# Edge masks made in place over long stretches, preparation begun at the score products, the sort's sums spread over six blocks

## The chip, the cores and the metric

The kernel runs on one core of a Trainium2 chip. The metric is device time in microseconds (us) of one execution, from the first to the last instruction with what lies around it. PE is the TensorE matmul, PEld its weight load, DVE VectorE, ACT ScalarE, POOL GpSimd and SP the engine that issues most DMAs.

## The reference, cut to what matters

A waveform of 2 x 4096 frames of 80 samples becomes 2 x 4096 tokens of 256 features (projection, layer norm, GELU). An attention with 16 heads of width 16 follows, and a mixture of low-rank experts. Only the attention matters here. Queries serve as keys too, and each token falls into one of 64 buckets per head:

```python
bits = (proj >= 0).astype(jnp.int32)
buckets = jnp.einsum('bshn,n->bsh', bits, 2 ** jnp.arange(NH, dtype=jnp.int32))
...
scores = jnp.einsum('bhsd,bhtd->bhst', q, q) / jnp.sqrt(jnp.float32(E))
same = (b_hs[:, :, :, None] == b_hs[:, :, None, :]).astype(scores.dtype)
coeff = NB - 2 + same
attn = jax.nn.softmax(scores * coeff, axis=-1)
out = jnp.einsum('bhst,bhtd->bhsd', attn, v)
```

So a score is multiplied by 63 where query and key share a bucket, and by 62 elsewhere. The kernel sorts the tokens of each head by bucket, and then most buckets lie within one run of neighbours.

## The kernel before, in words

**Loop.** 32 heads (2 batches x 16) are taken in 16 pairs. A head has 8 blocks (`CHUNKS`) of 512 queries, so a pair has 16 blocks, called b0 to b15 below (`g` in the code). A block has 8 steps (`n` counts the 128 steps of a pair); a step treats 4 key tiles of 128 keys against the 512 queries, in two units of two tiles (`u = 2n`, `2n + 1`).

**A step.** PE makes the score products of a unit (`fill`, L887, two matmuls) two steps ahead of their use, into one of three PSUM slots; a slot is free when ACT has taken the exponential (L743, one per unit) of the unit three earlier. Then PE multiplies the exponentials with the values (`values`, L898). In odd steps the first unit holds one tile of the block's own keys: DVE has made a coefficient row in the step before (`coefficient`, L1296) and multiplies half of the unit in PSUM (`own_scores`, L1304) before ACT may take it. After a block, DVE copies the sums (L1308), PE folds them (L906, in step 1 of the next block) and DVE divides (L1314, L1318).

**The preparation of the next block (`Prep`).** Keys and queries of a block carry, in partitions 64 to 127, one-hot rows that add the bucket's share to a score for the buckets cut by the block's edges. For each of the seven other stretches of 512 keys, DVE compares the codes with the bucket at the left or right edge into a small tile `mask` (`edge`, L1245) and multiplies that with the turned payload into `keys` (L1252). The own 512 keys get one comparison (L1256); the queries get one mask and one product for each edge (L1245, L1266), a shift (L1271) and a product (L1276). These pieces are handed out one step at a time (`pieces`); the first waits until ACT has taken all exponentials of the block before (`exp_done`). PE may not start a block before `prep_ready`, and its first product falls two steps before the block's start.

**The sort of the next pair.** DVE turns bucket codes into one-hot rows (`hot`, L1177, 8 x 512 columns, b2), makes running sums (`count`, L1185 and a copy of the last column L1188, 8 x 512, b3), and multiplies them with the one-hot rows (`mask_counts`, L1197, 8 x 512, b4). PE makes ranks from them in steps 51 to 54 (`rank_starts`, `ranks`). POOL scatters 32 payload tiles per head by rank (L636) and gathers 32 result tiles (L645), with one indirect DMA each. SP turns the scattered payload for the next head (`turn_payload`, at c == 3).

**Order.** Each engine runs its instructions in the order written; SP issues the query loads of the next block (L540 to L545) when ACT has finished the block before, so the rows of L540 mark the starts of blocks.

Of the kernel before, what the change touches and what calls it, by code (L numbers as in the profile page):

```python
# [57 lines left out]
SCATTERS = 4  # L58
HALF_RANK = 2048.0
# [31 lines left out]
def audio_tower(nc, x_t, w_tok, gamma, beta, wq_t, bq, wv_t, bv, hyper, hyper_b, base_w_t, base_b, lora_a, lora_b,  # L91
# [12 lines left out]
    with ExitStack() as ctx:  # L104
# [262 lines left out]
        MASKS = [2 + (c > 0) + (c < CHUNKS - 1) + CHUNKS - 1 for c in range(CHUNKS)]  # L367
# [37 lines left out]
        def _(sp):  # L405
# [146 lines left out]
            load_queries(0, 0)  # L552
            with sp.Fori(0, PAIRS) as pair:
                for g in range(PAIR_CHUNKS):
                    odd, c = g // CHUNKS, g % CHUNKS
                    h = pair * 2 + odd
                    sp.wait_ge(exp_done, pair * UNITS + (g * CHUNK_UNITS + 4))
                    if c < CHUNKS - 1:
                        load_queries(odd, c + 1, (lambda: sp.wait_ge(rank_psum, pair + 1)) if g == 1 else None)
                    else:  # L560
                        load_queries(1 - odd, 0)
                        key_base(0, turned_pay[:, 1 - odd, :], key_base_in[0])
# [12 lines left out]
                    if g == 1:  # L575
                        load_codes((pair * 2 + 2) & (ALL_HEADS - 1))
# [198 lines left out]
        def _(pe):  # L775
# [90 lines left out]
            def ranks(nth, first, last):  # L866

                if first == 0:
                    pe.wait_ge(starts_ready, nth + 1)
                    pe.wait_ge(counts_masked, nth * CHUNKS + CHUNKS)  # L870
# [107 lines left out]
        def _(dve):  # L978
# [193 lines left out]
            def hot(nth, k):  # L1172

                cols = slice(k * BANK, (k + 1) * BANK)
                if k == 0:
                    dve.wait_ge(codes_in, nth * 32 + 32)
                dve.tensor_scalar(hots[:, cols], hots[:, cols], bucket_col[:, 0:1], None, ALU.is_equal).then_inc(hot_made, 1)  # L1177

            def count(nth, k):

                cols = slice(k * BANK, (k + 1) * BANK)
                dve.wait_ge(hot_made, nth * CHUNKS + (k + 1))
# [11 lines left out]
            def mask_counts(nth, k):  # L1194
                cols = slice(k * BANK, (k + 1) * BANK)
                dve.wait_ge(counted, nth * CHUNKS + (k + 1))
# [19 lines left out]
            class Prep:  # L1216

                def __init__(self, pair, g):
# [3 lines left out]
                    self.base = MASKS_BEFORE[g]  # L1222

                def made(self, ins):
                    ins.then_inc(mask_made, 1)
                    self.n += 1
                    dve.wait_ge(mask_made, self.pair * PAIR_MASKS + (self.base + self.n))

                def begin(self, ahead):

                    if ahead is not None:
                        dve.wait_ge(exp_done, ahead)
# [9 lines left out]
                def edge(self, where, cols):  # L1242

                    m = mask[up, self.n % 2, :]
                    self.made(dve.tensor_scalar(m, codes[up, self.odd, cols], bounds[up, self.odd, where, self.c:self.c + 1], eye_sb[up, SHIFT:SHIFT + 1],  # L1245
                                                ALU.is_equal, ALU.max))
                    return m

                def other_keys(self, k):
                    cols = slice(k * BANK, (k + 1) * BANK)  # L1250
                    m = self.edge(LEFT if k < self.c else RIGHT, cols)
                    dve.tensor_tensor(keys[up, self.par, cols], m, turned_pay[up, self.odd, cols], ALU.mult)  # L1252

                def own_keys(self):
                    cols = slice(self.c * BANK, (self.c + 1) * BANK)
                    self.made(dve.tensor_scalar(keys[up, self.par, cols], codes[up, self.odd, cols], bucket_col[up, 0:1], GAIN, ALU.is_equal, ALU.mult))  # L1256

                def loaded(self):
# [4 lines left out]
                def edge_queries(self, where):  # L1263
                    m = self.edge(where, slice(self.c * BANK, (self.c + 1) * BANK))
                    to = queries[up, self.par, where, :]
                    dve.tensor_tensor(to, to, m, ALU.mult)  # L1266

                def own_queries(self):
                    cols = slice(self.c * BANK, (self.c + 1) * BANK)
                    to = queries[up, self.par, OWN, :]  # L1270
                    self.made(dve.tensor_scalar(to, codes[up, self.odd, cols], bucket_col[up, 0:1], NEAR, ALU.is_equal, ALU.subtract))  # L1271
                    nth = self.pair * CHUNKS + self.g // 2
                    dve.wait_ge(base_in[self.par], nth * 32 + 32)
                    if self.c < 2:
                        dve.wait_ge(key_base_in[self.par], (self.pair * 2 + self.odd) * 48 + 48)
                    dve.tensor_tensor(to, to, nu_b[up, self.par, :], ALU.mult).then_inc(prep_ready, 1)  # L1276
                    assert self.n == MASKS[self.c]

                def pieces(self, ahead):

                    others = [k for k in range(CHUNKS) if k != self.c]
                    edges = [w for w, there in ((LEFT, self.c > 0), (RIGHT, self.c < CHUNKS - 1)) if there]
# [203 lines left out]
```

## Time and profile before

| | us |
|---|---|
| median of three runs (lowest, highest) | 5674.23 (5667.1, 5680.59) |
| the profiled execution, its time | 5664.33 |
| its span | 5662.5 |
| PE busy | 5012.6 (89%) |
| DVE busy | 4257.2 (75%) |
| ACT busy | 4032.9 (71%) |
| POOL busy | 2277.2 (40%) |

A group's line gives line, engine, operation, output and inputs, shape and count; then busy time and mean ns of one; then the idle time of the engine just before and what ended it. In a timeline the columns are start, duration, and in brackets the idle time before with its releaser. The mean granted TensorE clock is 0.933 of 2.4 GHz over the span.

### The profile page before, as it was taken

To read this page: it belongs to the slowest core of one execution; us is meant where nothing else is said; L and a number is where in the kernel's file an instruction comes from. 1 tells how busy PE (TensorE), PEld (TensorE's weight loads), DVE (VectorE), ACT (ScalarE), POOL (GpSimd) and SP (SyncE) were. 2 spreads that over 40 slices of the span, in tenths; PEclk is the share of its full clock that TensorE was granted. 3 is DMA by queue.
4 is the path that set the end of the run, shared out by engine and by line. 5 is a ranking of instruction groups with operands and counts; after the bars stand their busy time and mean duration, and the time that the engine had idled before them with its cause. 6 is when DMAs were issued, how large, how long until landed. Compare 5 with 4: busy or idle time off the path is not lost.

```text
span 5662.5 us, 99529 instructions
## 1 busy us (share of the span) xinstructions
PE 5012.6 (89%) x29906; PEld 1611.2 (28%) x29906; DVE 4257.2 (75%) x10040; ACT 4032.9 (71%) x4291; POOL 2277.2 (40%) x2346
## 2 busy tenths in 40 slices
PE   6772599999999999999999989898989898999599
PEld 4441122222222222222222222222222222222266
DVE  5554587878787878787888888888888888878433
ACT  2221487888888788878887878787878787878411
POOL 2210344453535353535353626253544444444211
PEclk8775799999999999999999999999999999999787
DMA  5775433333434343333343334333333333333100
GB/s 72 83 81 63 76 66 70 57 72 60 73 63 73 61 73 63 65 67 68 62 73 60 72 59 74 61 68 67 69 62 71 62 65 64 65 70 60 38 26 33
DMA packets 1020012, 366.18 MB, mean 65 GB/s; under 512 B 872487, under 2 KB 990306, under 8 KB 1008738
## 3 DMA queue, kind: packets, MB, share of 16 engines
q1 hardware_dynamic: 952900, 316.28, 33.4%
q0 software_dynamic: 66560, 43.12, 4.2%
q8 instruction: 275, 4.51, 0.4%
q14 instruction: 277, 2.27, 0.1%
HBM read 127.63 MB, written 86.52 MB: 38 GB/s over the span
## 4 chain that ended last, share of the span: by engine, by line
PE 45%; DVE 25%; issue 15%; ACT 7%; DMA 3%; SPq 3%; POOL 1%; DVEq 1%; ACTq 0%; POOLq 0%
PE psum L898 19%; PE psum L887 19%; DVE mask L1245 8%; ACT work L743 6%; DVE psum L1304 4%; DVE counts L1185 3%; DVE coeff L1296 2%; PE psum L906 2%; SPq L428 2%; DMA pay_rows<-turned_pay 2%; DVE hots L1177 1%; PE psum L968 1%; PE psum L962 1%; DMA code_rows<-keys 1%; DVE keys L1252 1%
## 5 line engine op out<-in xcount | busy, mean ns | idle before, releaser
L743 ACT ACTIVATE work<-psum 128x1024 f32<-128x1024 f32 x4096 | 3853.0, 1037 | 873.5 <-DVE psum L1304 675.5
L887 PE MATMUL psum<-queries,keys 128*128 128x512 f16 x8192 | 2265.3, 388 | 345.7 <-ACT work L743 198.2
L898 PE MATMUL psum<-work,v_op 128*32 128x512 f32 x16384 | 2221.8, 615 | 0.2 <-ACT work L743 0.2
L887 PEld LDWEIGHTS psum<-queries,keys 128*128 128x128 f16 x8192 | 609.0, 101 | 2607.0 <-ACT work L743 2126.8
L1245 DVE TENSOR_SCALAR mask<-codes,bounds,eye_sb 64x512 f16<-64x512 f16 x2248 | 982.9, 437 | 389.9 <-ACT work L743 308.1
L636 POOL DMA_INDIRECT pay_sorted<-payload,rank_put x1056 | 1046.0, 991 | 322.1 <-issue 322.1
L645 POOL DMA_INDIRECT att_tok<-att_sorted,rank_get x1024 | 1008.9, 985 | 307.3 <-issue 307.1
L1304 DVE SCALAR_TENSOR_TENSOR psum<-psum,coeff 128x512 f32<-128x512 f32 x1024 | 714.9, 698 | 171.4 <-PE psum L887 150.2
L1252 DVE TENSOR_TENSOR keys<-mask,turned_pay 64x512 f16<-64x512 f16 x1799 | 761.3, 423 | 61.3
L898 PEld LDWEIGHTS psum<-work,v_op 128*32 128x32 f32 x16384 | 325.4, 109 | 888.3 <-issue 676.2
L625 POOL TENSOR_TENSOR payload<-side_cols,one 128x64 f16<-128x64 f16 x33 | 12.1, 368 | 1402.3 <-DMA payload<-pay_rows 1273.3
L1296 DVE TENSOR_SCALAR coeff<-codes,key_code 128x512 f16<-128x512 f16 x1024 | 382.6, 374 | 47.2 <-issue 32.2
L632 POOL TENSOR_TENSOR pace<-pace 1x1 f32<-1x1 f32 x65 | 13.5, 208 | 692.6 <-DVE rank_put L1206 389.0
L906 PEld LDWEIGHTS psum<-fold,sums 128*128 128x128 f32 x2048 | 280.0, 199 | 41.3 <-issue 3.8
L906 PE MATMUL psum<-fold,sums 128*128 128x32 f32 x2048 | 259.1, 272 | 0.8 <-DVE sums L1308 0.8
L606 POOL TENSOR_TENSOR rstd<-var_e,neg_half 128x4 f32<-128x4 f32 x48 | 48.7, 1015 | 503.6 <-DVE var_e L995 503.6
L1308 DVE COPY sums<-psum 128x512 f32<-128x512 f32 x256 | 176.5, 690 | 43.2 <-PE psum L898 29.5
L1266 DVE TENSOR_TENSOR queries<-queries,mask 64x512 f16<-64x512 f16 x449 | 190.8, 425 | 15.3
L1185 DVE TENSOR_TENSOR_SCAN counts<-hots,carry,one 128x512 f16<-128x512 f16 x136 | 182.9, 1344 | 3.7
L710 ACT ACTIVATE turned_pay<-work 128x1024 f16<-128x1024 f32 x16 | 16.9, 1056 | 212.3 <-DVE work L1043 212.3
L1276 DVE TENSOR_TENSOR queries<-queries,nu_b 64x512 f16<-64x512 f16 x257 | 108.7, 423 | 14.0 <-DVE queries L1271 0.2
L799 PE MATMUL psum<-work,codes 128*128 128x512 f32 x128 | 89.6, 864 | 24.8 <-ACT work L701 24.8
(145 smaller groups left out, 2295.5 us busy)
## 6 DMA issues: line engine op xcount, KB each, us to landing
queries<-turned_pay SPq DMA_DIRECT2D x514, 96.0 KB
payload<-pay_rows SPq DMA_DIRECT2D x34, 1024.0 KB, 6.8
codes<-side_rows SPq DMA_DIRECT2D x33, 1024.0 KB, 4.7
pay_rows<-turned_pay SPq DMA_DIRECT2D x64, 512.0 KB, 11.9
hots<-code_rows SPq DMA_DIRECT2D x34, 512.0 KB
pay_sorted<-payload,rank_put POOLq DMA_INDIRECT x1056
keys<-turned_pay SPq DMA_DIRECT2D x65, 256.0 KB
keys<-turned_pay SPq DMA_DIRECT2D x130, 128.0 KB
```

The lines of the kernel that those rows point to most:

```text
L636: pool.indirect_dma_start(pay_sorted, bass.IndirectOffsetOnAxis(rank_put[:, odd, t:t + 1], 0), payload[:, t, :].bitcast(UINT16), None).the ...
L645: pool.indirect_dma_start(att_tok[:, t, :], None, att_sorted, bass.IndirectOffsetOnAxis(rank_get[:, odd, t:t + 1], 0)).then_inc(gathered[t ...
L743: act.activation(work[:, n % P_SLOTS, half * UNIT:(half + 1) * UNIT], x_slot[SLOT_OF[u]], ACT.Exp, scale=FAR * SCORE).then_inc(exp_done, 1)
L887: mm = pe.matmul(x_slot[SLOT_OF[u]][:, j * BANK:(j + 1) * BANK], keys[:, c % 2, t * P:(t + 1) * P], queries[:, c % 2, side(c, t), :], star ...
L898: mm = pe.matmul(acc[c % 2][32 * j:32 * (j + 1), :], v_op[:, odd, t, :], work[:, n % P_SLOTS, j * BANK:(j + 1) * BANK], start=(step == 0), ...
L906: mm = pe.matmul(acc[par][:, i * 32:(i + 1) * 32], sums[:, i * P:(i + 1) * P], fold[:, :], start=True, stop=True)
L1185: dve.tensor_tensor_scan(counts[:, cols], hots[:, cols], one32[:, 0:1].broadcast_to((P, BANK)), carry[:, min(k, 1):min(k, 1) + 1], ALU.add ...
L1245: self.made(dve.tensor_scalar(m, codes[up, self.odd, cols], bounds[up, self.odd, where, self.c:self.c + 1], eye_sb[up, SHIFT:SHIFT + 1], A ...
L1252: dve.tensor_tensor(keys[up, self.par, cols], m, turned_pay[up, self.odd, cols], ALU.mult)
L1266: dve.tensor_tensor(to, to, m, ALU.mult)
L1296: dve.tensor_scalar(coeff[:, n // 2 % 2, :], codes[:, odd, c * BANK:(c + 1) * BANK], key_code[:, odd, t:t + 1], FAR, ALU.is_equal, ALU.add ...
L1304: dve.scalar_tensor_tensor(x, x, 1.0 / FAR, coeff[:, n // 2 % 2, :], ALU.mult, ALU.mult).then_inc(diag_done, 1)
```

## The change

- `Prep`: the edge masks over the keys go directly into `keys`, in one stretch up to the end of the own keys (LEFT) and one behind it (RIGHT), over all 4096 keys; two products of 2048 columns in place follow; the own 512 keys are written over that later. Both query masks go to their own half of `mask` and one product covers both edges.
- The preparation, and the SP loads of queries, no longer wait for the exponentials (`exp_done`) but for score products (`filled`).
- The one-hot rows and the masked sums of the sort are made in 4 pieces of 1024 columns; the 8 running sums stay; all are spread over b0 to b5. The codes of a pair are loaded in b7 of the pair before it instead of b1 (those of the second pair before the loop).

```diff
+HOTS_AT = [2, 8, 16, 24]
+COUNTS_AT = [6, 10, 14, 22, 30, 34, 38, 46]
+MASKS_AT = [18, 26, 40, 47]
...
             load_queries(0, 0)
+            sp.wait_ge(rank_psum, 1)
+            load_codes(2)
             with sp.Fori(0, PAIRS) as pair:
...
-                    sp.wait_ge(exp_done, pair * UNITS + (g * CHUNK_UNITS + 4))
+                    sp.wait_ge(filled, pair * UNITS + (g * CHUNK_UNITS + 1))
                     if c < CHUNKS - 1:
-                        load_queries(odd, c + 1, (lambda: sp.wait_ge(rank_psum, pair + 1)) if g == 1 else None)
+                        load_queries(odd, c + 1)
                     else:
-                        load_queries(1 - odd, 0)
+                        load_queries(1 - odd, 0, (lambda: sp.wait_ge(rank_psum, pair + 2)) if g == 7 else None)
...
-                    if g == 1:
-                        load_codes((pair * 2 + 2) & (ALL_HEADS - 1))
+                    if g == 7:
+                        load_codes((pair * 2 + 4) & (ALL_HEADS - 1))
...
-                cols = slice(k * BANK, (k + 1) * BANK)
+                cols = slice(j * UNIT, (j + 1) * UNIT)
...
-                def begin(self, ahead):
-                    if ahead is not None:
-                        dve.wait_ge(exp_done, ahead)
+                def begin(self, read):
+                    if read is not None:
+                        dve.wait_ge(filled, read)
...
-                def other_keys(self, k):
-                    cols = slice(k * BANK, (k + 1) * BANK)
-                    m = self.edge(LEFT if k < self.c else RIGHT, cols)
-                    dve.tensor_tensor(keys[up, self.par, cols], m, turned_pay[up, self.odd, cols], ALU.mult)
+                def in_edge(self, to, where, cols):
+                    return self.mark(dve.tensor_scalar(to, codes[up, self.odd, cols], bounds[up, self.odd, where, self.c:self.c + 1],
+                                                       eye_sb[up, SHIFT:SHIFT + 1], ALU.is_equal, ALU.max))
+                def key_masks(self):
+                    cut = self.own.stop if self.c else 0
+                    for where, cols in ((LEFT, slice(0, cut)), (RIGHT, slice(cut, SEQ))):
+                        if cols.stop > cols.start:
+                            self.keys_masked = self.in_edge(keys[up, self.par, cols], where, cols)
+                def key_rows(self, half):
+                    cols = slice(half * SEQ // 2, (half + 1) * SEQ // 2)
+                    self.wait(self.keys_masked)
+                    to = keys[up, self.par, cols]
+                    self.keys_made = self.mark(dve.tensor_tensor(to, to, turned_pay[up, self.odd, cols], ALU.mult))
...
-                    yield lambda: (self.begin(ahead), self.other_keys(others[0]))
-                    yield lambda: self.other_keys(others[1])
-                    yield lambda: (self.other_keys(others[2]), self.other_keys(others[3]))
-                    yield lambda: self.other_keys(others[4])
-                    yield lambda: (self.other_keys(others[5]), self.other_keys(others[6]))
-                    yield lambda: (self.own_keys(), self.loaded(), self.edge_queries(edges[0]))
-                    yield lambda: ([self.edge_queries(w) for w in edges[1:]], self.own_queries())
+                    yield lambda: (self.begin(read), self.key_masks())
+                    yield lambda: None
+                    yield lambda: self.key_rows(0)
+                    yield lambda: None
+                    yield lambda: (self.query_masks(), self.key_rows(1))
+                    yield lambda: (self.edge_queries(), self.own_shift())
+                    yield lambda: (self.own_keys(), self.own_queries())
                     yield lambda: None
...
-                        prep = ahead.pieces(pair * UNITS + (g * CHUNK_UNITS + 4))
+                        prep = ahead.pieces(pair * UNITS + max(g * CHUNK_UNITS, 1))
...
+                    if n in HOTS_AT:
+                        hot(pair + 1, HOTS_AT.index(n))
+                    if n in COUNTS_AT:
+                        count(pair + 1, COUNTS_AT.index(n))
+                    if n in MASKS_AT:
+                        mask_counts(pair + 1, MASKS_AT.index(n))
+                    if n == MASKS_AT[-1]:
+                        total(pair + 1)
```

## Rows read from the trace of the kernel before

**Rows 1.** Groups by line, whole span: ACT's exponentials and POOL's scatter.

```profile
L743 ACT ACTIVATE work<-psum 128x1024 f32<-128x1024 f32 x4096 | 3853.0, 1037 | 873.5 <-DVE psum L1304 675.5 <-PE psum L887 185.2 <-issue 8.1
...
L636 POOL DMA_INDIRECT pay_sorted<-payload,rank_put x1056 | 1046.0, 991 | 322.1 <-issue 322.1
```

**Rows 2.** Timeline of SP's queue over one pair: b0, b1, b3, b4, b6, b8, next b0.

```profile
2961.08 1.35 SPq L540 DMA_DIRECT2D queries<-turned_pay  x2
...
2985.82 1.36 SPq L540 DMA_DIRECT2D queries<-turned_pay  x2
...
3021.53 1.27 SPq L540 DMA_DIRECT2D queries<-turned_pay  x2
...
3047.86 1.33 SPq L540 DMA_DIRECT2D queries<-turned_pay  x2
...
3082.82 1.28 SPq L540 DMA_DIRECT2D queries<-turned_pay  x2
...
3117.24 1.29 SPq L540 DMA_DIRECT2D queries<-turned_pay  x2
...
3251.48 1.29 SPq L540 DMA_DIRECT2D queries<-turned_pay  x2
```

**Rows 3.** Timeline of PE at the end of b5 and start of b6.

```profile
3079.36 1.07 PE L898 MATMUL psum<-work,v_op 128*32 128x512 f32 x8
...
3081.32 1.07 PE L898 MATMUL psum<-work,v_op 128*32 128x512 f32 x8
...
3085.35 1.07 PE L898 MATMUL psum<-work,v_op 128*32 128x512 f32 x8
...
3086.79 0.98 PE L906 MATMUL psum<-fold,sums 128*128 128x32 f32 x8
3087.60 0.60 PE L887 MATMUL psum<-queries,keys 128*128 128x512 f16 x2
3088.12 1.07 PE L898 MATMUL psum<-work,v_op 128*32 128x512 f32 x8
```

**Rows 4.** Busy time in b3 and b5: length, PE, PEld, DVE, ACT, POOL, clock, DMA.

```profile
3020.00:3047.00 27.00, 19.25 (x109) 4.45 (x106) 24.29 (x47) 15.76 (x18) 2.37 (x3) 0.94 0.59 64
...
3066.00:3082.00 16.00, 15.78 (x102) 4.44 (x102) 13.89 (x32) 14.38 (x17) 0.77 (x2) 1.00 0.47 90
```

**Rows 5.** DVE groups within b5, 3066 to 3082 us.

```profile
L1245 DVE TENSOR_SCALAR mask<-codes,bounds,eye_sb 64x512 f16<-64x512 f16 x9 | 3.7, 416 | 1.8 <-ACT work L743 1.4 <-DVE keys L1256 0.2
L1252 DVE TENSOR_TENSOR keys<-mask,turned_pay 64x512 f16<-64x512 f16 x7 | 3.0, 422 | 0.2
L1304 DVE SCALAR_TENSOR_TENSOR psum<-psum,coeff 128x512 f32<-128x512 f32 x4 | 2.8, 700 | 0.1
L1296 DVE TENSOR_SCALAR coeff<-codes,key_code 128x512 f16<-128x512 f16 x4 | 1.4, 354 | 0.1
```

**Rows 6.** DVE groups within b3; then one wait of ACT there.

```profile
L1185 DVE TENSOR_TENSOR_SCAN counts<-hots,carry,one 128x512 f16<-128x512 f16 x8 | 10.3, 1283 | 0.2
...
3031.82 3.77 ACT L743 ACTIVATE work<-psum 128x1024 f32<-128x1024 f32 x4 [3.38 <-DVE psum L1304]
```

**Rows 7.** DVE groups over the whole span: prices of other widths.

```profile
L999 DVE TENSOR_SCALAR work<-hidden,mv,rstd 128x256 f32 x104 | 35.9, 409 | 29.4 <-POOL rstd L606 29.4
L1043 DVE TENSOR_TENSOR work<-psum,codes 128x1024 f32<-128x1024 f32 x16 | 19.2, 1202 | 0.0
L1025 DVE TENSOR_TENSOR work<-work,codes 128x512 f32<-128x512 f32 x16 | 11.1, 692 | 0.6
L1106 DVE TENSOR_SCALAR work<-work 32x4096 f32<-32x4096 f32 x1 | 2.3, 2282 | 0.0
L1192 DVE TENSOR_SCALAR totals<-carry 128x1 f32<-128x1 f32 x17 | 2.6, 154 | 0.3
```

**Rows 8.** L1245 alone in b10 (length, busy, clock, DMA); then L636's durations.

```profile
3151.00:3168.00 17.00, 4.22 (x9) 1.00 0.17 30
...
L636 POOL DMA_INDIRECT pay_sorted<-payload,rank_put x1056: 954/958/1220, 554.9 to 5197.1; - x176
```

More of the change, by code:

```diff
@@ L366, in audio_tower @@
         FIRST_LOADS, WEIGHT_LOADS = 3, 18
-        MASKS = [2 + (c > 0) + (c < CHUNKS - 1) + CHUNKS - 1 for c in range(CHUNKS)]
+        MASKS = [(c > 0) + (c < CHUNKS - 1) + 2 + (c > 0) + (c < CHUNKS - 1) + 1 for c in range(CHUNKS)]
         PAIR_MASKS = 2 * sum(MASKS)
@@ L1170, in _, with hot @@
             dve.memset(att_tok[:, :, :], 0.0).then_inc(att_added, 1)
-            def hot(nth, k):
-                cols = slice(k * BANK, (k + 1) * BANK)
-                if k == 0:
+            def hot(nth, j):
+                cols = slice(j * UNIT, (j + 1) * UNIT)
+                if j == 0:
                     dve.wait_ge(codes_in, nth * 32 + 32)
@@ L1222, in __init__, with mark, wait @@
                     self.base = MASKS_BEFORE[g]
-                def made(self, ins):
+                    self.own = slice(self.c * BANK, (self.c + 1) * BANK)
+                    self.edges = [w for w, there in ((LEFT, self.c > 0), (RIGHT, self.c < CHUNKS - 1)) if there]
+                def mark(self, ins):
                     ins.then_inc(mask_made, 1)
                     self.n += 1
-                    dve.wait_ge(mask_made, self.pair * PAIR_MASKS + (self.base + self.n))
-                def begin(self, ahead):
-                    if ahead is not None:
-                        dve.wait_ge(exp_done, ahead)
+                    return self.n
+                def wait(self, n):
+                    dve.wait_ge(mask_made, self.pair * PAIR_MASKS + (self.base + n))
+                def begin(self, read):
+                    if read is not None:
+                        dve.wait_ge(filled, read)
                     if self.c == 0:
@@ L1259, in loaded, with query_masks, edge_queries @@
+                def own_keys(self):
+                    self.wait(self.keys_made)
+                    dve.tensor_scalar(keys[up, self.par, self.own], codes[up, self.odd, self.own], bucket_col[up, 0:1], GAIN, ALU.is_equal, ALU.mult)
+                def query_masks(self):
+                    for w in self.edges:
+                        self.queries_masked = self.in_edge(mask[up, w, :], w, self.own)
+                def edge_queries(self):
                     nth = self.pair * CHUNKS + self.g // 2
@@ L1261, in loaded, with own_shift @@
                     dve.wait_ge(shift_in[self.par], nth * 32 + 32)
[L1263 to L1266, printed above, removed]
+                    self.wait(self.queries_masked)
+                    both = slice(self.edges[0], self.edges[-1] + 1)
+                    to = queries[up, self.par, both, :]
+                    dve.tensor_tensor(to, to, mask[up, both, :], ALU.mult)
+                def own_shift(self):
+                    to = queries[up, self.par, OWN, :]
+                    self.shifted = self.mark(dve.tensor_scalar(to, codes[up, self.odd, self.own], bucket_col[up, 0:1], NEAR, ALU.is_equal, ALU.subtract))
                 def own_queries(self):
-                    cols = slice(self.c * BANK, (self.c + 1) * BANK)
-                    to = queries[up, self.par, OWN, :]
-                    self.made(dve.tensor_scalar(to, codes[up, self.odd, cols], bucket_col[up, 0:1], NEAR, ALU.is_equal, ALU.subtract))
                     nth = self.pair * CHUNKS + self.g // 2
@@ L1275, in own_queries, with pieces @@
                         dve.wait_ge(key_base_in[self.par], (self.pair * 2 + self.odd) * 48 + 48)
+                    self.wait(self.shifted)
+                    to = queries[up, self.par, OWN, :]
                     dve.tensor_tensor(to, to, nu_b[up, self.par, :], ALU.mult).then_inc(prep_ready, 1)
                     assert self.n == MASKS[self.c]
[L1279 to L1289 removed]
+                def pieces(self, read):
+                    yield lambda: (self.begin(read), self.key_masks())
[5 more added lines that the diff above has]
+                    yield lambda: (self.own_keys(), self.own_queries())
                     yield lambda: None
@@ L1374, in head_pair @@
                             dve.memset(wait_carrier[:, :], 0.0).then_inc(acc_free, 1)
-            for k in range(CHUNKS):
-                hot(0, k)
+            for j in range(CHUNKS // 2):
+                hot(0, j)
             for k in range(CHUNKS):
@@ L1380, in _ @@
             total(0)
-            for k in range(CHUNKS):
-                mask_counts(0, k)
+            for j in range(CHUNKS // 2):
+                mask_counts(0, j)
             start_columns(0)
```

29 lines of the change are left out of this document (5 added, 24 removed).

## The prediction

> **What bounds the kernel now.** I read the groups by line first, then SP's queue for the length of each block, then the timelines of PE and DVE inside blocks. The reader should see that two engines take turns as the bound within a pair of heads.
>
> SP's rows give the blocks of one pair [rows 2]: b0 lasts 24.74 us, b1 to b5 together 97.00, of which b3 alone takes 26.33, b6 and b7 together 34.42, and b8 to b15 134.24, that is 16.78 each. The pair lasts 290.4.
>
> PE's floor stands in its timeline: with no wait a step takes 3081.32 - 3079.36 = 1.96 us (1.965 over several steps), and the step with the fold 3088.12 - 3085.35 = 2.77, 0.81 more [rows 3]. A block can therefore not be shorter than 8 x 1.965 + 0.81 = 16.53 us. Block b5 is nearly there: PE is busy 15.78 of 16.00 us at a granted clock of 1.00 [rows 4]. ACT is no bound: 3853.0/4096 = 0.94 us for one exponential, 15.1 per block [rows 1].
>
> Block b3 is another matter: DVE is busy 24.29 of 27 us, PE only 19.25, and ACT waits up to 3.38 us for the product that DVE makes in PSUM [rows 4, 6]. That product stands behind the running sums in DVE's order. So DVE sets b2 to b4, where the sort's work lies, and just misses PE's floor elsewhere, since even in b5 it is busy 13.89 us and stands 1.4 us more at the first edge mask, waiting for ACT [rows 4, 5]. What can be won is the distance of b1 to b5 and b8 to b15 from PE's floor.
>
> **The change: the preparation.** For one block DVE loses 7 key masks (7 x 0.416 = 2.91 us), 7 key products (7 x 0.422 = 2.95) and two products of the query edges (0.84) [rows 5], together 6.70.
>
> It gains one or two masks over 4096 columns together, two products of 2048 and one of 1024. The price of a product: in f32, 512 columns take 692 ns and 1024 take 1202 [rows 7], so 1.0 ns a column and a fixed part of about 0.17 us; in f16, 422 ns at 512 [rows 5] leave about 0.25 us, half the f32 rate. 2048 columns then cost 1.2 us, 1024 about 0.68.
>
> A mask of this width the trace does not show. Upper bound: the whole of 416 ns less the 154 of a one-column instruction scales with the columns, 0.51 ns each, which is also the f32 rate (2282 ns for 4096); with two starts that is 2.4 us [rows 5, 7]. Lower bound: the f32 instruction with the same two per-partition operands takes 409 ns for 256 columns [rows 7], of which 256 x 0.52 = 133 are columns and 276 fixed; taken from 416 that leaves 0.27 ns per f16 column, so 1.12 + 2 x 0.28 = 1.67 us. I take 1.67, because that row has the same operands. Added: 1.67 + 2.4 + 0.68 = 4.75. DVE saves about 1.95 us per block (1.2 at the upper bound) and is left with 13.89 - 1.95 = 11.9 of work, some 12.5 with the gaps between instructions.
>
> The wait for ACT (1.4 us per block) goes, since the score products of the block before were issued two steps earlier. In the next place DVE waits only for the product that its next `own_scores` needs, and PE sets that. SP's loads start about two steps, 3.9 us, earlier by the same exchange; nothing waits for them, so I cost this at nothing. Were the cover gone, it would show as DVE's wait for DMAs at the query edges.
>
> **The change: the sort.** Its work per pair becomes 8 running sums of 1.28 + 0.15 us (the copy of one column priced as the one-column row) [rows 6, 7], 4 masked products of 0.68 and 4 one-hot rows of about 0.35 + 0.13 = 0.5 (as the coefficient row, which has the same shape of operands [rows 5], plus 512 columns): 11.4 + 2.7 + 2.0 + 0.15 = 16.3. By step numbers it adds 1.9 us to b0, 3.4 to b1, 2.6 to b2 and b3, 2.9 to b4 and 3.0 to b5. Over 12.5 that is 15.9 at most: below 16.53 in every block.
>
> What it leaves is bunching. DVE's share of two steps is 12.5/4 = 3.1 us; with a running sum 4.55, against PE's 3.93, so the next `own_scores` is 0.6 late. How late may it be? From the first product of a unit, PE's 0.60 [rows 3], DVE's 0.70 [rows 5] and two exponentials of 0.94 [rows 1] make 3.2 of the 3.93 until PE needs the slot: 0.6 to 0.7 us may pass, less hand-overs. So a lump costs between nothing and its whole 1.43. In b1 and b4 two sums stand four steps apart and the two steps between are fuller than the mean. I take 1 us per pair for all eight, bounds 0 and 11.4. I take it near the low end because the slack row by row almost covers it.
>
> The moved load of the codes: SP waits in b7 for the ranks, which PE makes in the steps just around its first product of b7; behind that wait stand the query loads and the key rows of b8, needed 10 us later, and nobody waits for the codes themselves until step 2 of the next pair. Cost nothing; cover lost, it would be a wait of DVE in b7.
>
> The first pair's sort, ahead of the loop, has 8 instructions fewer: 8 x 0.15 = 1.2 us.
>
> **A rule against it.** Where POOL works, DVE's mask takes 4.22/9 = 469 ns in place of 416, and POOL's indirect DMA up to 1220 ns in place of 954 [rows 5, 8]. The Trainium skill, SBUF — State Buffer, section Who interferes with whom, says that a VectorE instruction in a two-port mode and a GpSimd instruction exclude each other for the whole of whichever came first, so that a stretch of over 1 us would hold POOL up that long. By the trace alone the mean cost is 53 ns on a DVE instruction; by the rule POOL could lose more than a microsecond at a stretch. The trace agrees in kind, not in size, and it has no mask that long. What this would do is the rival with the slower end below.
>
> **The sum.** b1 to b5: 97.00 - 5 x 16.53 - 1.0 = 13.35 us. b8 to b15: 134.24 - 8 x 16.53 = 2.0. b0 with its loop head and b6, b7 with the ranks stay. 15.35 x 16 pairs = 246, with the first sort 247. The profiled execution took 5664.3 us: 5417 after. The median of the runs shown lies 0.17% above it: 5427.
>
> **Rivals.**
> *Lumps lost.* Each running sum delays the chain by its whole length: 11.4 in place of 1.0 per pair, 166 us more, 5593. For it: in b3 every sum does lengthen the block today. Against: there eight follow in one block, with DVE beyond PE's time. Chance 0.14, most of it for a part of the loss.
> *Nothing won.* All 16.3 us of the sort stay in series with PE, so that the change does not do what its spreading says: 97.00 + 2.0 - 82.65 - 16.3 is about nothing, 5674. Chance 0.03; b0, b1 and b5 would have to grow by DVE's whole added work, though DVE has room there.
> *Slower: POOL starved.* A head lasts 132 us after the change. POOL's 32 scatters and 32 gathers at 0.99 + 0.31 [rows 1] take 83 of it, 49 are free. If the long stretches slowed each indirect DMA by over 0.77 us, the scatter would end after SP wants to turn the payload, and each further 0.1 costs 64 x 0.1 x 32 = 205 us; at 0.89, a mean of 1.88 us, the gain is gone, and at 1.95 the time is about 5810. Against: DVE's comparisons take less time in all than before. Chance 0.03.
> *More won.* The lumps cost nothing and the ranks and the loop head lose 2 us, because DVE is ahead: 3 x 16 = 48 more, 5379. Chance 0.08.
> The forecast has 0.72, with a range of its own from 5395 to 5470.
>
> About 0.2% is what a measurement of this kernel can tell from no change. Faster by more: 0.72 + 0.14 + 0.08 = 0.94, of which I give 0.01 to same; same 0.03 + 0.01; slower 0.03. The range reaches from the better rival to the middle of the lost lumps: 5380 to 5520; it holds the upper mask price too (0.73 us more in blocks that are already full, b1, b4 and b5: 2.2 x 16 = 35).
>
> **What would show it.** Each of b1 to b5 lasts 16.5 to 17.2 us; the mask on `keys` takes 1.67 us per block in all (2.4 if the upper bound holds) with no wait for ACT; the longest wait of ACT for `own_scores` falls under 1 us outside the loop head; PE's step stays at 1.965; b0 stays near 24.7. The prediction is wrong if blocks with a running sum last over 17.5 us, if DVE waits for a DMA at the query edges, or if the indirect DMAs grow beyond 1.8 us.

## The result, and the profile after

The changed kernel takes 5396.97 us (median of four runs, 5393.93 to 5398.6), the kernel before, on the same chip, 5670.66 (four runs, 5664.73 to 5680.59). The ratio is 0.9515 with a 95% interval of 0.9499 to 0.9532. The forecast, 5427 us, was 30 too high. The profiled execution took 5398.6 us with a span of 5396.8, against 5664.33 before.

The chain of work that ended last, by engine, is read first. The row of the kernel before:

```profile
PE 45%; DVE 25%; issue 15%; ACT 7%; DMA 3%; SPq 3%; POOL 1%; DVEq 1%; ACTq 0%; POOLq 0%
```

and of the changed kernel:

```profile
PE 83%; DMA 4%; issue 4%; DVE 3%; SPq 3%; ACT 2%; POOL 1%; ACTq 0%; DVEq 0%; POOLq 0%
```

DVE's quarter of the chain is gone: two engines took turns before, one sets the time now. The groups of the page after say the same (ACT's and PE's lines stand five higher than before, DVE's `coefficient` and `own_scores` twenty):

```profile
L748 ACT ACTIVATE work<-psum 128x1024 f32<-128x1024 f32 x4096 | 3872.6, 1030 | 579.5 <-DVE psum L1324 324.5
...
L1324 DVE SCALAR_TENSOR_TENSOR psum<-psum,coeff 128x512 f32<-128x512 f32 x1024 | 716.1, 699 | 917.6 <-PE psum L892 908.5
...
L1268 DVE TENSOR_TENSOR keys<-keys,turned_pay 64x2048 f16<-64x2048 f16 x514 | 628.9, 1224 | 8.0
```

ACT waits 324.5 us for DVE's `own_scores`, where it waited 675.5 [rows 1]; DVE now stands before `own_scores` for 908.5 us because PE has not made the product yet. A long wait of an engine for PE is what spare room on it looks like.

The blocks are again read from SP's queue, b0, b1, b3, b4, b5, b6, b8 and the next b0:

```profile
2819.59 1.28 SPq L543 DMA_DIRECT2D queries<-turned_pay  x2
2844.90 1.30 SPq L543 DMA_DIRECT2D queries<-turned_pay  x2
...
2877.97 1.28 SPq L543 DMA_DIRECT2D queries<-turned_pay  x2
2894.51 1.32 SPq L543 DMA_DIRECT2D queries<-turned_pay  x2
2911.92 1.32 SPq L543 DMA_DIRECT2D queries<-turned_pay  x2
2928.45 1.32 SPq L543 DMA_DIRECT2D queries<-turned_pay  x2
...
2963.26 1.39 SPq L543 DMA_DIRECT2D queries<-turned_pay  x2
...
3095.54 1.29 SPq L543 DMA_DIRECT2D queries<-turned_pay  x2
```

Against [rows 2], b1 to b5 fell from 97.00 to 83.55 us, b3 alone from 26.33 to 16.54, and b8 to b15 from 134.24 to 132.28, which is 16.54 each. b0 takes 25.31 and b6 with b7 34.81. One block of this pair up to b5 is longer than 16.54: b4, 17.41. (SP's rows follow the score products now, so each lies about two steps earlier than before; they still stand one block apart.) The pair of [rows 2] is the shortest of the fourteen whole pairs behind the first, 290.4 us where their mean is 293.1; this one, 275.95, is near its mean of 275.8.

Busy time in stretches of the changed kernel: the loop over the pairs, b0, b1, b4, b8 and the experts' stage (length, then PE, PEld, DVE, ACT, POOL, granted clock, DMA):

```profile
626.00:5032.00 4406.00, 4309.02 (x27672) 1223.35 (x27672) 3194.99 (x5838) 3891.87 (x4111) 2291.43 (x2168) 0.99 0.39 70
2819.60:2844.90 25.30, 18.06 (x108) 4.60 (x110) 14.01 (x27) 16.20 (x17) 10.37 (x11) 0.87 0.31 59
2844.90:2861.40 16.50, 16.50 (x108) 4.60 (x112) 14.65 (x27) 14.91 (x17) 12.84 (x13) 1.00 0.18 29
2894.50:2911.90 17.40, 16.77 (x108) 4.54 (x112) 14.95 (x28) 15.80 (x17) 0.00 (x0) 1.00 0.30 89
2963.30:2979.80 16.50, 16.50 (x108) 4.60 (x107) 11.54 (x23) 15.12 (x17) 12.84 (x13) 1.00 0.49 93
5080.00:5397.00 317.00, 279.24 (x1056) 195.43 (x1056) 108.31 (x464) 38.98 (x64) 55.17 (x33) 0.75 0.08 27
```

The same two stages of the kernel before:

```profile
627.00:5307.00 4680.00, 4407.12 (x27672) 1203.74 (x27672) 3833.64 (x8782) 3872.25 (x4111) 2068.31 (x2168) 0.98 0.37 66
5355.00:5662.00 307.00, 269.20 (x1056) 189.19 (x1056) 108.36 (x464) 38.98 (x64) 55.17 (x33) 0.78 0.08 28
```

The loop lost 274 us, 17.1 per pair. The experts' stage (the last rows), which the diff does not touch, took 10 us more with the same number of instructions, at a granted clock of 0.75 in place of 0.78. In b1, which holds two running sums, PE is busy from end to end: 16.50 of 16.50 us.

### The profile page after: what moved, and what is told of

It is laid out like the page before. It is cut to its first block, busy times and chain, and to the rows that moved or that the text cites. A ratio compares the mean times of both kernels' runs of the same rounds, so it can differ in the third digit from the quotient of the medians.

```text
span 5396.8 us, 94728 instructions
## 1 busy us (share of the span) xinstructions
PE 4918.5 (91%) x29906; PEld 1634.5 (30%) x29906; DVE 3615.7 (67%) x7077; ACT 4052.5 (75%) x4291; POOL 2500.5 (46%) x2346
## 4 chain that ended last, share of the span: by engine, by line
PE 83%; DMA 4%; issue 4%; DVE 3%; SPq 3%; ACT 2%; POOL 1%; ACTq 0%; DVEq 0%; POOLq 0%
PE psum L903 37%; PE psum L892 36%; PE psum L911 4%; DMA pay_rows<-turned_pay 2%; SPq L431 2%; ACT work L748 1%; PE psum L973 1%; PE psum L967 1%; PE psum L955 1%; DMA code_rows<-keys 1%; PE psum L976 1%; ACT turned_pay L717 1%; POOL pay_sorted L641 1%; SPq L432 1%; POOL att_tok L650 1%
## 5 line engine op out<-in xcount | busy, mean ns | idle before, releaser
L748 ACT ACTIVATE work<-psum 128x1024 f32<-128x1024 f32 x4096 | 3872.6, 1030 | 579.5 <-DVE psum L1324 324.5
L892 PE MATMUL psum<-queries,keys 128*128 128x512 f16 x8192 | 2198.5, 384 | 169.7 <-DVE queries L1298 73.4
L892 PEld LDWEIGHTS psum<-queries,keys 128*128 128x128 f16 x8192 | 633.4, 101 | 2323.6 <-ACT work L748 1589.6
L1324 DVE SCALAR_TENSOR_TENSOR psum<-psum,coeff 128x512 f32<-128x512 f32 x1024 | 716.1, 699 | 917.6 <-PE psum L892 908.5
L641 POOL DMA_INDIRECT pay_sorted<-payload,rank_put x1056 | 1168.6, 1107 | 323.3 <-issue 323.3
L650 POOL DMA_INDIRECT att_tok<-att_sorted,rank_get x1024 | 1106.9, 1081 | 307.4 <-issue 307.2
L1268 DVE TENSOR_TENSOR keys<-keys,turned_pay 64x2048 f16<-64x2048 f16 x514 | 628.9, 1224 | 8.0
L1254 DVE TENSOR_SCALAR keys<-codes,bounds,eye_sb 64x4096 f16<-64x4096 f16 (+6 forms) x449 | 387.5, 901 | 60.9 <-PE psum L892 53.9
L1254 DVE TENSOR_SCALAR mask<-codes,bounds,eye_sb 64x512 f16<-64x512 f16 x449 | 183.8, 445 | 8.5
L1285 DVE TENSOR_TENSOR queries<-queries,mask 64x1024 f16<-64x1024 f16 (+1 forms) x257 | 164.8, 641 | 14.4 <-DMA nu_b<-side_rows 6.4
```

What stands on the lines that cost most here:

```text
L641: pool.indirect_dma_start(pay_sorted, bass.IndirectOffsetOnAxis(rank_put[:, odd, t:t + 1], 0), payload[:, t, :].bitcast(UINT16), None).the ...
L650: pool.indirect_dma_start(att_tok[:, t, :], None, att_sorted, bass.IndirectOffsetOnAxis(rank_get[:, odd, t:t + 1], 0)).then_inc(gathered[t ...
L748: act.activation(work[:, n % P_SLOTS, half * UNIT:(half + 1) * UNIT], x_slot[SLOT_OF[u]], ACT.Exp, scale=FAR * SCORE).then_inc(exp_done, 1)
L892: mm = pe.matmul(x_slot[SLOT_OF[u]][:, j * BANK:(j + 1) * BANK], keys[:, c % 2, t * P:(t + 1) * P], queries[:, c % 2, side(c, t), :], star ...
L1254: return self.mark(dve.tensor_scalar(to, codes[up, self.odd, cols], bounds[up, self.odd, where, self.c:self.c + 1], eye_sb[up, SHIFT:SHIFT ...
L1268: self.keys_made = self.mark(dve.tensor_tensor(to, to, turned_pay[up, self.odd, cols], ALU.mult))
```

## The experiments

The theory: between two `own_scores`, a window of two steps, the chain has 0.6 to 0.7 us to spare; what DVE's work in a window exceeds that by goes into the time, window by window, not by the block's mean. The main rivals in the expectations are that DVE's total per block decides, or that one part of the change, the spreading, carries the gain.

### Undone and done by parts

**The spreading alone**, in the kernel before (with its pieces of 1024 columns and the earlier load of the codes):

```diff
+HOTS_AT = [2, 8, 16, 24]
+COUNTS_AT = [6, 10, 14, 22, 30, 34, 38, 46]
+MASKS_AT = [18, 26, 40, 47]
...
+                    if n in COUNTS_AT:
+                        count(pair + 1, COUNTS_AT.index(n))
```

> The sort's work as in the changed kernel, the preparation as before (short masks, wait for the exponentials). Theory (a block lasts as long as the busier of PE, 16.53 us, and DVE): DVE keeps 13.9 us of work, 0.6 of gaps and 1.4 of waiting, 15.9 per block, and with the sort's 2.6 to 3.4 us b1 to b5 last 18.5 to 19.3 us each, 94 us in place of 97: about 50 to 65 us won, some 5605 us. Rival (spreading alone breaks the queue behind the eight sums and carries the gain): 5410 to 5450 us.

Measured: 5609.26 us, 0.9961 (0.9949 to 0.9974) of the kernel before: 22 us of 5632, less than the theory's 50 to 65 and far from the rival's 5450. SP's rows of one pair give b1 to b5 20.19, 18.71, 19.49, 19.14 and 18.47, together 96.00. The long block b3 is gone and every block has its share of the same loss. On the mean of the fourteen pairs b1 to b5 fell from 97.8 to 95.6 us, and b0 took 0.8 of that back.

**The preparation alone**, with the earlier beginning, and the sort left in b2 to b4 (`key_masks`, `key_rows` and the rest of `Prep` as in the change):

```diff
-                    yield lambda: (self.begin(ahead), self.other_keys(others[0]))
+                    yield lambda: (self.begin(read), self.key_masks())
```

> The preparation as in the changed kernel (long masks, early start), the sort as before in b2 to b4. Theory: b2 and b4 fall to PE's 16.5 us, b3 to DVE's 12.5 + 11.9 = 24.4, b8 to b15 to 16.53: 9 us per pair, about 145 us won, some 5525 us. Rival (spreading carries the gain): b3 stays near 26 us and under 60 us are won, above 5610.

Measured: 5442.9 us, 0.9668 (0.9649 to 0.9687), 189 us won, more than the theory's 145. b3 still holds all eight sums:

```profile
2597.60:2619.40 21.80, 18.28 (x108) 4.49 (x104) 21.11 (x35) 13.83 (x15) 7.38 (x7) 0.92 0.74 81
```

DVE is busy 21.11 of 21.80 us there; b1 and b2 take 16.54 each. So the long masks with the earlier beginning are worth 0.033 (the masks without it were not run), the spreading 0.004 by itself and 0.015 on top of them. The theory was too small: it put 24.4 us for b3, with 12.5 of DVE's time beside the sort, where DVE's busy time without the sort is 11.54 us a block (b8 above); and it counted from the 97.00 of a pair that is 0.8 under the mean.

**The beginning alone**, in the kernel before:

```diff
-                        dve.wait_ge(exp_done, ahead)
+                        dve.wait_ge(filled, ahead)
```

(the same for SP, and the count that is waited for).

> The kernel before with one edit: preparation and query loads wait for score products in place of exponentials. Theory: DVE's 1.4 us of waiting per block go, worth their length where DVE is the bound (b2 to b4: 4.2 us) and 0.4 in b1 and b8 to b11: 6 us per pair, some 95 us won, 5575 us. Rival (the wait only moves to the next product from PE, DVE stays as late as it was): within 15 us of before.

Measured: 5607.07 us, 0.9956 (0.9941 to 0.9971): 25 us, nearer the rival's no more than 15 than the theory's 95. (Against this run the long masks of the run before are worth 0.9956 - 0.9668 = 0.029.) DVE's groups of the kernel before:

```profile
L1245 DVE TENSOR_SCALAR mask<-codes,bounds,eye_sb 64x512 f16<-64x512 f16 x2248 | 982.9, 437 | 389.9 <-ACT work L743 308.1 <-DVE keys L1256 31.6 <-DMA nu_b<-side_rows 3.9
...
L1304 DVE SCALAR_TENSOR_TENSOR psum<-psum,coeff 128x512 f32<-128x512 f32 x1024 | 714.9, 698 | 171.4 <-PE psum L887 150.2
```

and with the earlier beginning:

```profile
L1245 DVE TENSOR_SCALAR mask<-codes,bounds,eye_sb 64x512 f16<-64x512 f16 x2248 | 985.0, 438 | 94.5 <-DVE keys L1256 31.6 <-PE psum L887 6.0 <-DMA nu_b<-side_rows 3.8
...
L1304 DVE SCALAR_TENSOR_TENSOR psum<-psum,coeff 128x512 f32<-128x512 f32 x1024 | 715.3, 699 | 408.0 <-PE psum L887 389.1
```

The idle time before the mask fell by 295 us, and 237 of it came back further on, before `own_scores`, as a wait for PE. The wait was spare room in a window whose end PE sets; moving it wins little.

**The beginning undone**, in the changed kernel (for SP too, and the count that is waited for):

```diff
-                        dve.wait_ge(filled, read)
+                        dve.wait_ge(exp_done, read)
```

> The changed kernel with the waits for exponentials back, long masks and spread sort kept. Theory: 1.4 us of waiting return to each block; DVE has 13.9 us and 16.5 to 17.3 with the sort, so b1, b4 and b5 lengthen by 0.3 to 0.8 us: 1.5 to 2.5 us per pair, 25 to 40 us more, 5420 to 5440. Rival (DVE has room for the wait in every block): 5397 to 5405 us.

> The changed kernel once more, for comparison on the same chip: 5397 us within 0.2%.

Measured on one chip: the changed kernel 5380.13 us, 0.9512 (0.9495 to 0.9529), and with the late beginning 5394.78, 0.9541 (0.9525 to 0.9556); their runs do not overlap (5372.52 to 5386.43 and 5390.63 to 5398.27). The time of the changed kernel is 0.3% under the first one, where 0.2% was allowed; the ratio is the same. The late beginning costs 14.6 us, between both expectations. SP's rows of one pair show b1, b2 and b3 at 16.85, 16.66 and 17.00 in place of 16.54, and b8 to b15, which hold no piece of the sort, stay at 16.54. On the mean of the fourteen pairs the three blocks gain 1.0 us together, but b4 loses 0.5 of it (its stall, below, is gone), and b0 is 0.4 longer, for which no run here gives the cause. So that the wait costs only where a window holds a piece of the sort is not shown.

**The masks undone**, in the changed kernel (512 columns at a time, as before; spreading and beginning kept):

```diff
-                    yield lambda: (self.begin(read), self.key_masks())
+                    yield lambda: (self.begin(ahead), self.other_keys(others[0]))
```

> The changed kernel with the short masks and products of before, early start and spread sort kept. Theory: DVE has 14.5 us per block and 17.1 to 17.9 with the sort in b1 to b5, b6 to b15 stay at PE's floor: 4 to 5 us per pair more than the changed kernel, about 70 us, 5465 us. Rival (with the wait gone and the sort spread DVE has room enough): 5397 to 5410 us.

Measured: 5591.68 us, 0.9930 (0.9910 to 0.9951). Both numbers expected were far too low; by (0.9930 - 0.9515) x 5664 the long masks, undone last, are worth 235 of the 274 us won. DVE's timeline within b1 of this kernel:

```profile
2640.02 0.70 DVE L1309 SCALAR_TENSOR_TENSOR psum<-psum,coeff 128x512 f32<-128x512 f32 x1 [1.01 <-PE psum L892]
...
2644.94 1.28 DVE L1190 TENSOR_TENSOR_SCAN counts<-hots,carry,one 128x512 f16<-128x512 f16 x1
2646.26 0.15 DVE L1193 CAST carry<-counts 128x1 f32<-128x1 f16 x1
2646.44 0.70 DVE L1309 SCALAR_TENSOR_TENSOR psum<-psum,coeff 128x512 f32<-128x512 f32 x1
...
2650.57 0.70 DVE L1309 SCALAR_TENSOR_TENSOR psum<-psum,coeff 128x512 f32<-128x512 f32 x1
...
2656.70 0.70 DVE L1309 SCALAR_TENSOR_TENSOR psum<-psum,coeff 128x512 f32<-128x512 f32 x1
...
2660.20 0.70 DVE L1309 SCALAR_TENSOR_TENSOR psum<-psum,coeff 128x512 f32<-128x512 f32 x1 [1.13 <-PE psum L892]
```

The four windows last 6.42, 4.13, 6.13 and 3.50 us, against 16.53/4 = 4.13 that PE needs. The two with a sum are long by 2.3 and 2.0; without the sum's 1.5 they would already be at 4.9 and 4.6. The only window with spare room is the last, where DVE stands 1.13 us, and it can't lend it. That the short masks fill windows without a sum too shows in b8 to b15: 134.5 us on the mean, where the theory held them at the 132.28 of PE's floor. DVE's mean in b1 (the fourth number) shows none of this:

```profile
2636.37:2655.93 19.56, 17.22 (x108) 4.30 (x112) 17.04 (x38) 14.99 (x16) 15.29 (x15) 1.00 0.13 25
```

In the changed kernel the same windows of b1 last 4.76, 3.91, 4.39 and 3.47 us.

### The size of a lump

Each running sum made twice, in the changed kernel:

```diff
+                for i in range(2):
+                    dve.tensor_tensor_scan(counts[:, cols], hots[:, cols], ...)
+                    dve.wait_ge(counted, nth * (2 * CHUNKS) + (2 * k + i + 1))
```

> The changed kernel with each running sum made twice in a row, which doubles the lump (2.8 us in place of 1.43) at the same eight places. Theory (a lump costs what exceeds the 0.6 to 0.7 us by which own_scores may be late): 3.1 + 2.8 = 5.9 us against PE's 3.93 leave 1.9, of which 1.2 to 1.3 are lost at each of the seven sums outside b0: 9 us per pair, about 145 us more than the changed kernel, 5540 us. Rival (only DVE's total per block counts): b1 18.5, b4 18.1, b5 16.8, the others at PE's floor: 3.7 us per pair, 60 us more, 5457 us.

Measured: 5493.79 us, 0.9759 (0.9736 to 0.9782) of a kernel before at 5636.43; against the changed kernel's 0.9515 that is 0.0244, 138 us. By the windows it should be 145, by DVE's total 60. Each of the 16 x 8 second sums, 1.32 us with its hand-over, paid 138/128 = 1.08 of it. So the first sum just fits into the spare room and the second finds almost none. SP's rows give b1 18.48, b2 17.73, b3 18.10 and b5 17.70, where DVE's total would have left b2 and b3 at PE's floor.

### The one stall that is left

Nine of the fourteen whole pairs behind the first have one block near 17.4, always b4; the others have b1 to b5 at 82.67 us, that is 5 x 16.53. DVE's timeline at the end of b3 by SP's rows (the expectations below call the long block b3):

```profile
2889.35 0.69 DVE L1285 TENSOR_TENSOR queries<-queries,mask 64x1024 f16<-64x1024 f16 x1
2889.96 1.38 DVE L1289 TENSOR_SCALAR queries<-codes,bucket_col 64x512 f16<-64x512 f16 x1
...
2892.48 1.28 DVE L1190 TENSOR_TENSOR_SCAN counts<-hots,carry,one 128x512 f16<-128x512 f16 x1
...
2893.99 0.70 DVE L1324 SCALAR_TENSOR_TENSOR psum<-psum,coeff 128x512 f32<-128x512 f32 x1
```

POOL's and ACT's at the same time:

```profile
2889.40 1.79 POOL L656 TENSOR_TENSOR hidden<-hidden,att_tok 128x512 f32 x1 [4.16 <-DMA att_tok<-att_sorted,rank_get]
...
2894.72 3.77 ACT L748 ACTIVATE work<-psum 128x1024 f32<-128x1024 f32 x4 [1.58 <-DVE psum L1324]
```

The comparison takes 1.38 us beside POOL's add (0.41 in b1, with no add); the sum behind it makes `own_scores` late, and ACT waits 1.58 us. Two experiments take away one of the two each. **The add in eight pieces:**

```diff
-                pool.tensor_tensor(rows, rows, att_tok[:, :, :], ALU.add).then_inc(att_added, 1)
+                for i in range(8):
+                    rows = hidden[:, bass.ds(b * TT + i * 4, 4), bass.ds(local * DH, DH)]
+                    ins = pool.tensor_tensor(rows, rows, att_tok[:, i * 4:(i + 1) * 4, :], ALU.add)
+                ins.then_inc(att_added, 1)
```

> The changed kernel with POOL's add of the gathered rows made in 8 pieces of 4 token tiles in place of one. In the trace of the changed kernel b3 lasts 17.4 us in most pairs, where a DVE mask of 0.35 us takes 1.38 while this add (1.79 us) runs. Theory (POOL's instruction holds DVE's comparison up for its whole length, and the running sum behind it then comes too late): the comparison waits for one piece at most, b3 falls to 16.5 us, 0.6 us per pair on the mean, 8 to 12 us less, 5386 us. Rival (the lump of mask, one-hot row and sum in b3 is what is too late): b3 and the time stay, 5397 us.

**The sum moved out of that window:**

```diff
-COUNTS_AT = [6, 10, 14, 22, 30, 34, 38, 46]
-MASKS_AT = [18, 26, 40, 47]
+COUNTS_AT = [6, 10, 14, 18, 22, 34, 38, 46]
+MASKS_AT = [26, 28, 40, 47]
```

> The changed kernel with the running sum of b3 moved to b2 (step 18) and two masked products at steps 26 and 28, so that no sum stands behind the comparison that POOL's add holds up. Both theories of b3 expect 16.5 us for it; b2 then carries 3.4 us of sort, as b1 does, and stays at 16.5 to 16.7. 8 to 12 us less than the changed kernel, 5386 us. If b2 pays what b3 gains, 5397 us.

The durations of the comparison over the whole run (lowest, median and highest, in ns), in the changed kernel:

```profile
L1289 DVE TENSOR_SCALAR queries<-codes,bucket_col x257: 348/353/1473, 625.2 to 5025.2; 64x512 f16<-64x512 f16 x129
```

and with the add in pieces:

```profile
L1291 DVE TENSOR_SCALAR queries<-codes,bucket_col x257: 349/365/457, 609.5 to 5018.4; 64x512 f16<-64x512 f16 x129
```

So it is the add's length that held it. Both edits mend the block: b4 is 16.53 with the sum moved, and b3 and b4 are 16.53 and 16.66 with the add in pieces. Neither made the kernel faster, though 8 to 12 us less was expected of each: 5388.37 us with the add in pieces (0.9526, 0.9510 to 0.9542) and 5389.85 with the sum moved (0.9533, 0.9517 to 0.9549), beside 5380.13 for the changed kernel on the same chip. The time went back into b0: on the mean of the fourteen pairs b4 gave 0.4 and 0.5 us, and b0 took 1.2 and 1.3, from 25.4. With the sum moved, b0 and b1:

```profile
2815.61:2842.27 26.66, 20.92 (x108) 5.69 (x111) 14.08 (x27) 16.35 (x17) 10.05 (x12) 0.81 0.31 56
2842.27:2858.81 16.54, 16.54 (x108) 4.64 (x112) 14.69 (x27) 15.01 (x17) 12.88 (x13) 1.00 0.17 29
```

Two b0s of the changed kernel in the run beside it:

```profile
2534.88:2559.39 24.51, 18.79 (x108) 5.12 (x112) 14.13 (x27) 16.23 (x17) 10.39 (x10) 0.86 0.32 61
2809.15:2833.10 23.95, 18.17 (x108) 4.64 (x112) 14.17 (x27) 16.22 (x17) 10.66 (x10) 0.86 0.33 62
```

PE issues the same 108 matmuls in each, but at a mean granted clock of 0.81 it is busy 20.92 us, at 0.86 some 18.5: more of the block runs at the lower level, 1.2 GHz in place of 2.4. With the sum moved all b0 behind the first take 26.6 to 26.8; in the changed kernel they vary from 23.93 to 27.02. Why the low stretch behind the loop head is long in every pair of these two runs, none here settles; the last experiment shows that the missing stall alone does not make it so.

### Half as many loop heads

That points at b0. The body of the loops of PE, ACT and DVE holds two pairs and is run eight times, in the changed kernel:

```diff
+            with pe.Fori(0, PAIRS // 2) as two:
+                for second in range(2):
+                    pair_steps(two, second)
```

(ACT and DVE likewise.)

> The changed kernel with the loop over pairs on PE, ACT and DVE run 8 times over a body of two pairs in place of 16 times over one; same work and order. What the changed kernel leaves above PE's floor stands at the loop's head: b0 lasts 25 us in place of 16.5, with PE waiting for nothing the profile shows, a table load on ACT, and PE at half its clock for 6.8 to 10.2 us behind that. Theory (it is the branch back): every second b0 falls to 16.5 to 17 us, 8 x 8.8 = 70 us less, ratio to the kernel before about 0.939, some 5310 us. Rival (the first block of a pair is long by its own work: the attended rows' store, the next head's keys): b0 stays, 5380 to 5397 us.

Measured: 5312.41 us, 0.9389 (0.9373 to 0.9406), as expected. The b0 in the middle of the body and the b0 at the loop head:

```profile
2510.50:2527.10 16.60, 16.60 (x109) 4.70 (x112) 13.95 (x26) 14.82 (x16) 12.17 (x12) 1.00 0.48 88
2777.70:2804.00 26.30, 21.08 (x108) 5.80 (x112) 14.04 (x27) 16.35 (x17) 10.26 (x12) 0.81 0.31 57
```

The block is 16.6 us without the loop's jump and 26.3 with it (25.4 on the mean of the seven behind the first). **With the sum moved as well** (both edits together):

> Both edits: two pairs in the loop's body, and the running sum of b3 moved to b2. With the sum moved alone b3 came to PE's floor, but every b0 then had the longer half-clock stretch. Theory: b3 gives 0.5 us per pair, the eight b0 left last 26.7 us in place of 25 on the mean: 9 won, 10 to 13 lost, within 8 us of the run with two pairs alone. Rival (the moved sum wins once half of the loop heads are gone): 8 us or more below it.

Measured: 5301.4 us, 0.9384 (0.9368 to 0.9401) of a kernel before at 5651.39. It is the lowest median of all, 350 us under the kernel before and 11 under the version without the move, the rival's side, but the interval doesn't tell these two apart. What the theory rested on did not come: b1 to b5 take 82.67 in every pair, without a stall, and yet five of the seven b0s behind a jump take only 24.1 to 24.8 us, and two 26.7 and 27.2. One of the five:

```profile
2772.99:2797.55 24.56, 18.81 (x108) 5.14 (x112) 14.01 (x27) 16.21 (x17) 9.53 (x10) 0.86 0.33 61
```

## Why the prediction was right, and where its sizes were off

**The bound.** PE's floor of 16.53 us became the length of the block, as forecast: b8 to b15 lost 1.96 us of the 2.0 forecast, b1 to b5 13.45 of 13.35 in the pair shown. Two of the signs named fell short, both by the stall in b4: it lasts 17.3 to 17.5 us in nine pairs, over the 17.2 named and at the edge of the 17.5 that was to speak against the prediction, and ACT waits 1.58 us for `own_scores` there, over the 1 us named.

**The prices.** DVE's groups of the changed kernel, by shape:

```profile
L1254 DVE TENSOR_SCALAR keys<-codes,bounds,eye_sb 64x4096 f16<-64x4096 f16 x65 | 89.0, 1369 | 7.9 <-PE psum L892 6.2
L1254 DVE TENSOR_SCALAR keys<-codes,bounds,eye_sb 64x2048 f16<-64x2048 f16 x64 | 49.6, 819 | 9.1 <-PE psum L892 7.2
L1202 DVE TENSOR_TENSOR counts<-counts,hots 128x1024 f16<-128x1024 f16 x68 | 46.6, 689 | 1.5
L1182 DVE TENSOR_SCALAR hots<-hots,bucket_col 128x1024 f16<-128x1024 f16 x68 | 32.7, 485 | 2.1
L1254 DVE TENSOR_SCALAR keys<-codes,bounds,eye_sb 64x512 f16<-64x512 f16 x32 | 13.5, 422 | 0.0
```

A column of the mask costs (1369 - 422)/3584 = 0.264 ns, where 0.27 was worked out from [rows 5, 7], and two stretches of 2048 take 2 x 819 = 1.64 us, where 1.67 was taken. The upper bound of 2.4 is out. The products came at 1224 and 689 ns (1200 and 680 forecast), the one-hot row at 485 (500).

**The lumps.** A sum costs nearly nothing in the chain, as forecast: on the mean of the fourteen pairs b1 to b5 take 83.23 us, 0.6 over PE's floor, where 1.0 was set aside. The sum doubled shows that this is just so, and not because DVE has room in the mean. The rival with lost lumps describes the kernel with short masks, not this one.

**What was mis-sized: the pair before, and b0.** The forecast gives the pair after as 24.74 + 5 x 16.53 + 1.0 + 34.42 + 8 x 16.53 = 275.05 us, and the mean pair of the loop after is 4406/16 = 275.4. But 15.35 was taken from one pair of 290.4, and the mean pair before is 4680/16 = 292.5; so the loop lost 274 us in place of 246. By SP's rows of the fourteen pairs, the 1.9 us per pair that the sum lacks have three parts. The mean b1 to b5 before is 97.84, not 97.00: 0.8. The lumps cost 0.4 less than was set aside. And b0, held to stay, fell from 26.55 to 25.50 on the mean: 1.05 (b6 and b7 took 0.35 back). The pair shown hides this, with 24.74 before, nearly the shortest of 24.71 to 27.67, and 25.31 after. This is a part of the rival in which more is won; why b0 fell, no run settles.

**What was not foreseen, and took 10 of them back:** the experts' stage, longer at a lower granted clock. The other traces speak against the change as its cause: in the last 317 us PE is busy 269.2 us in the kernel before and 279.2 in the changed one, but 277.0 and 278.8 with the spreading or the beginning alone, and 266.6 in the changed kernel with each sum made twice. What sets it, no run settles. So that the forecast missed by only 30 us is in part luck: 28 more in the loop, 10 back here, and some 12 because it was put 10 above the profiled execution before while the profiled one after lies 2 above its median.

**The wait at the first mask.** The prediction let it "go" with 1.4 us per block. It went, but as room on DVE: alone it is worth 25 us, on top of the other parts 14.6. The order of worth is the masks, then the spreading on top of them, then the beginning.

**b6, b7 and the codes.** b6 and b7 took 34.81 against 34.42. The load of the codes behind the ranks costs DVE no wait.

**POOL.** It wasn't starved, but its indirect DMAs grew. The durations of its scatter (lowest, median and highest, in ns):

```profile
L641 POOL DMA_INDIRECT pay_sorted<-payload,rank_put x1056: 954/959/2171, 554.1 to 4928.1; - x176
```

The highest rose from 1220 [rows 8] to 2171, past the 1.8 us named as a sign; but the rival's sum goes by the mean, and that rose only from 991 [rows 1] to 1107. The mean's rise comes with the long masks: with them and the sort as before the two are 2171 and 1108, with short masks and the spread sort 1782 and 1003, with the earlier beginning alone 1219 and 999. In the pair shown a scatter of 1.76 us at 2821.73 runs beside a mask of 3072 columns (1.09 us), one of 2.15 us at 2972.14 beside a product of 2048 (1.23 us).

The rule of the Trainium skill that was weighed (SBUF — State Buffer, Who interferes with whom), that one of the two engines is held for the whole of the other's instruction, agrees in size here: DVE's comparison is longer by 1 us beside POOL's add of 1.79, and not when the add is in pieces. The page states it for a VectorE instruction in a two-port mode, and no row shows the mode. For POOL's scatter, longer by up to 1.2 us, no run isolates the DVE instruction. The prediction took only DVE's mean loss of 53 ns and missed that one held comparison in front of a sum is enough for the 0.9 us of b4. It had set aside 1 us per pair for the lumps, and nine of fourteen pairs use 0.9 of it.

## What to carry to other kernels

Spare room counts window by window: an engine that feeds a chain at fixed points must finish its work between two of them, and a mean busy share of 87% (17.04 of 19.56) hid windows half as long again as they may be. So shorten the fixed work first (the long masks with the earlier beginning, 189 us) and spread the lumps after (22 us alone, some 85 on top). And a forecast that multiplies one period must use the mean period of the stretch, not one that was at hand, and must not take as fixed a part that varies from pair to pair, as b0 does.

## What the runs showed of the hardware

A loop head costs this kernel some 9 us per pass. PE's timeline in b0 of the changed kernel:

```profile
2821.45 1.06 PE L903 MATMUL psum<-work,v_op 128*32 128x512 f32 x8
2824.47 0.60 PE L892 MATMUL psum<-queries,keys 128*128 128x512 f16 x2 [1.95 <-ACT work L748]
2830.37 1.03 PE L892 MATMUL psum<-queries,keys 128*128 128x512 f16 x2 [5.30 <-issue]
```

and ACT's:

```profile
2822.09 1.28 ACT L748 ACT_TABLE_LOAD   x1 [1.79 <-issue]
```

ACT loads its table again after its jump, and PE stands 5.30 us for nothing that the profile shows; then the granted clock is low (0.87 over this b0, 1.00 in b1). Eight loop heads fewer were worth 0.9512 - 0.9389 = 0.0123, 70 us, nearly as much as the spreading on top of the masks. The Trainium skill (Runtime: NRT & Kernel Launch, Instruction fetch mechanics) says that a taken branch to a place outside the loaded window stalls the engine for a fetch. PE's wait agrees with it in place, but no row shows what fills it.

Taking the last stall out of the blocks did not shorten the kernel with sixteen loop heads: 0.4 to 0.5 us per pair was won in b4 on the mean, and b0 lost more at a lower granted clock. With eight loop heads b0 did not lose it (25.2 us on the mean of seven, 25.4 without the move).

An f16 comparison on 64 partitions with two operands per partition costs 0.264 ns a column and 0.29 us besides, so that seven short masks (7 x 422 = 2954 ns) cost more than twice one over all 4096 columns (1369).
